# Wave attention in a decoder kernel: one candidate sample per position, and a tile's squeeze and output among the next tile's steps

### What does this kernel compute?

```python
sample_pos = centers[None, :, None] + stride_grid[None, None, :] * freq_avg[..., None] + phase_avg[..., None]
valid = (sample_pos >= 0) & (sample_pos < l)
idx = jnp.clip(sample_pos.astype(jnp.int32), 0, l - 1)
values = jnp.take_along_axis(x[:, :, None, :], idx[:, :, :, None], axis=1)
...
scores = qk[..., None] * rel * SCALE            # rel = |stride_grid| * freq_avg
env = jnp.exp(-rel / jnp.clip(decay_avg, 0.1, None)[:, :, None, None])
attn = jax.nn.softmax(scores_masked, axis=-1) * env * mask.astype(x.dtype)
attn = attn / (attn.sum(-1, keepdims=True) + 1e-08)
out = jnp.einsum('blhsd,blhs->blhd', values, attn).reshape(b, l, c)
se = jax.nn.sigmoid(jax.nn.silu(out @ w_se1 + b_se1) @ w_se2 + b_se2)
return jax.nn.silu((out * se) @ w_out)          # added to x
```

### What does the change do?

`spots` now finds one candidate for each position j (rounded up, held within the grid) and works on a pair of samples at a time; E holds one weight for each head, j and position, and `matrix` is one product E times flag, written to A. In the tile, `excite` and `residual` of the tile before stand among the steps of the current tile, and the orders on ScalarE and TensorE follow.

```diff
-        E = [st.sb(f"E{j}", [P, H, 2, P]) for j in range(2)]
+        E = [st.sb(f"E{j}", [P, H, P]) for j in range(2)]
@@ VectorE
-            def spots(m, t):
-                j = t % 2
-                f, ph = fpd[:, t, 0:1], fpd[:, t, 1:2]
-                ts(smp[j][:, 0, :], J, inv[:, t, 0:1], shift[:, t, :], ALU.mult, ALU.add)
-                ts(smp[j][:, 0, :], smp[j][:, 0, :], MAGIC, -MAGIC, ALU.add, ALU.add)
-                ts(smp[j][:, 1, :], smp[j][:, 0, :], 1.0, None, ALU.add)
-                ts(off[j][:, :, :], smp[j][:, :, :], f, cent, ALU.mult, ALU.add)
-                for k in range(2):
-                    last = dve.scalar_tensor_tensor(off[j][:, k, :], off[j][:, k, :], ph, J, ALU.add, ALU.subtract)
-                link(last)
-                stt(smp[j][:, :, :], smp[j][:, :, :], -1.0, smp[j][:, :, :], ALU.mult, ALU.max)
...
-                ts(flag[j][:, :, :], off[j][:, :, :], 0.0, None, ALU.is_ge)
-                stt(flag[j][:, :, :], off[j][:, :, :], 1.0, flag[j][:, :, :], ALU.is_lt, ALU.mult)
-                stt(flag[j][:, :, :], smp[j][:, :, :], float(NS // 2), flag[j][:, :, :], ALU.is_le, ALU.mult)
-                ts(smp[j][:, :, :], smp[j][:, :, :], f, near[:, t, :], ALU.mult, ALU.subtract)
...
-                dve.tensor_tensor(dist[j][:, :, :], smp[j][:, :, :], flag[j][:, :, :], ALU.mult).then_inc(s["dist_ready"], 1)
+            def spots(m, p):
+                pair = range(2 * p, 2 * p + 2)
+                at, where, hit, away = smp[p], off[p], flag[p], dist[p]
+                for k, t in enumerate(pair):
+                    last = dve.tensor_scalar(at[:, k, :], J, inv[:, t, 0:1], shift[:, t, :], ALU.mult, ALU.add)
+                link(last)
+                ts(at[:, :, :], at[:, :, :], MAGIC, MAGIC - NS // 2, ALU.add, ALU.max)
+                ts(at[:, :, :], at[:, :, :], MAGIC + NS // 2, -MAGIC, ALU.min, ALU.add)
+                for k, t in enumerate(pair):
+                    last = dve.tensor_scalar(where[:, k, :], at[:, k, :], fpd[:, t, 0:1], cent, ALU.mult, ALU.add)
+                link(last)
+                for k, t in enumerate(pair):
+                    dve.scalar_tensor_tensor(where[:, k, :], where[:, k, :], fpd[:, t, 1:2], J, ALU.add, ALU.subtract)
+                stt(at[:, :, :], at[:, :, :], -1.0, at[:, :, :], ALU.mult, ALU.max)
+                need(dve, "A_ready", m, T, 2 * p + 2 - T)
+                ts(hit[:, :, :], where[:, :, :], 0.0, None, ALU.is_ge)
+                for k, t in enumerate(pair):
+                    dve.tensor_scalar(at[:, k, :], at[:, k, :], fpd[:, t, 0:1], near[:, t, :], ALU.mult, ALU.subtract)
+                stt(hit[:, :, :], where[:, :, :], 1.0, hit[:, :, :], ALU.is_lt, ALU.mult)
+                need(dve, "E_ready", m, T, 2 * p + 2 - T)
+                dve.tensor_tensor(away[:, :, :], at[:, :, :], hit[:, :, :], ALU.mult).then_inc(s["dist_ready"], 1)
@@ matrix
-                tt(E[j][:, :, :, :].rearrange("p h k j -> p h (k j)"), E[j][:, :, :, :].rearrange("p h k j -> p h (k j)"),
-                   spread(flag[j][:, :, :].rearrange("p k j -> p (k j)"), 1, H), ALU.mult)
-                if t >= 2:
-                    dve.wait_ge(s["at_done"], count(m, 2 * T, 2 * (t - 1)))
-                dve.tensor_tensor(A[j][:, :, :], E[j][:, :, 0, :], E[j][:, :, 1, :], ALU.add).then_inc(s["A_ready"], 1)
+                need(dve, "at_done", m, 2 * T, 2 * (t - 1))
+                dve.tensor_tensor(A[j][:, :, :], E[j][:, :, :], spread(flag[t // 2][:, j, :], 1, H), ALU.mult)\
+                   .then_inc(s["A_ready"], 1)
@@ VectorE, tile
-            def tile(m, start_next=True):
                 spots(m, 0)
+                if previous:
+                    excite(before(m))
                 spots(m, 1)
+                matrix(m, 0)
+                if previous:
+                    residual(before(m))
+                matrix(m, 1)
                 sums(m)
-                for t in range(T):
-                    matrix(m, t)
-                    if t + 2 < T:
-                        spots(m, t + 2)
+                matrix(m, 2)
+                matrix(m, 3)
                 if start_next:
                     waves(after(m))
+                    samples(after(m), 0)
+                    samples(after(m), 1)
                 attended(m)
                 if start_next:
-                    samples(after(m), 0)
+                    samples(after(m), 2)
                 squeeze(m)
-                if start_next:
-                    samples(after(m), 1)
-                excite(m)
-                if start_next:
-                    samples(after(m), 2)
-                residual(m)
@@ ScalarE, tile (begin and finish are cut into three parts each; conditions for the first and last tile left out)
-                exps(m, 0)
-                for t in range(T):
-                    if t + 1 < T:
-                        exps(m, t + 1)
-                    copies(m, t)
-                    if t == 1 and start_next:
-                        begin(after(m))
-                if start_next:
-                    waves(after(m))
-                finish(m)
-                if start_next:
-                    samples(after(m))
+                exps(m, 0)
+                begin(after(m), 0)
+                exps(m, 1)
+                finish(before(m), 2)
+                copies(m, 0)
+                begin(after(m), 1)
+                exps(m, 2)
+                copies(m, 1)
+                begin(after(m), 2)
+                exps(m, 3)
+                waves(after(m))
+                copies(m, 2)
+                copies(m, 3)
+                finish(m, 0)
+                samples(after(m))
+                finish(m, 1)
@@ TensorE, tile (conditions left out in the same way; turn: the transposes of A; weigh: the products with A; project: the output product)
+                project(before(m))
+                turn(m, 0)
+                begin(after(m), 0)
+                turn(m, 1)
+                weigh(m, 0)
+                begin(after(m), 1)
+                turn(m, 2)
+                weigh(m, 1)
+                turn(m, 3)
+                weigh(m, 2)
+                weigh(m, 3)
+                squeeze_and_excite(m)
```

More of the change, by code:

```diff
@@ L3473, in wave_attention @@
     W3 = 3 * H
-    LINKS = 30 + 13 * T
+    LINKS = 51
     with ExitStack() as ctx:
@@ L3522, in after, with before, need @@
             return (m[0], m[1] + 1)
+        def before(m):
+            return (m[0], m[1] - 1)
+        def need(eng, sem, m, per, extra):
+            if m[0] is not None or count(m, per, extra) > 0:
+                eng.wait_ge(s[sem], count(m, per, extra))
         @block.sync
@@ L3593, in samples @@
                        .then_inc(s["e1_ready"], 1)
+                    need(dve, "E_ready", m, T, 0)
                     tt(slope[:, :, :], qk[:, :, :], spread(inv[:, :, 2], 2, H), ALU.subtract)
@@ L3600, in samples @@
                     tt(shift[:, :, 0], shift[:, :, 0], inv[:, :, 0], ALU.mult)
-                    ts(shift[:, :, 0], shift[:, :, 0], -0.5, None, ALU.add)
             def sums(m):
@@ L3609, in sums @@
                 link(dve.reciprocal(norm[:, :, :], norm[:, :, :]))
-            def spots(m, t):
-                j = t % 2
-                f, ph = fpd[:, t, 0:1], fpd[:, t, 1:2]
-                ts(smp[j][:, 0, :], J, inv[:, t, 0:1], shift[:, t, :], ALU.mult, ALU.add)
-                ts(smp[j][:, 0, :], smp[j][:, 0, :], MAGIC, -MAGIC, ALU.add, ALU.add)
-                ts(smp[j][:, 1, :], smp[j][:, 0, :], 1.0, None, ALU.add)
-                ts(off[j][:, :, :], smp[j][:, :, :], f, cent, ALU.mult, ALU.add)
-                for k in range(2):
-                    last = dve.scalar_tensor_tensor(off[j][:, k, :], off[j][:, k, :], ph, J, ALU.add, ALU.subtract)
-                link(last)
-                stt(smp[j][:, :, :], smp[j][:, :, :], -1.0, smp[j][:, :, :], ALU.mult, ALU.max)
-                if t >= 2:
-                    dve.wait_ge(s["A_ready"], count(m, T, t - 1))
-                ts(flag[j][:, :, :], off[j][:, :, :], 0.0, None, ALU.is_ge)
-                stt(flag[j][:, :, :], off[j][:, :, :], 1.0, flag[j][:, :, :], ALU.is_lt, ALU.mult)
-                stt(flag[j][:, :, :], smp[j][:, :, :], float(NS // 2), flag[j][:, :, :], ALU.is_le, ALU.mult)
-                ts(smp[j][:, :, :], smp[j][:, :, :], f, near[:, t, :], ALU.mult, ALU.subtract)
-                if t >= 2:
-                    dve.wait_ge(s["E_ready"], count(m, T, t - 1))
-                dve.tensor_tensor(dist[j][:, :, :], smp[j][:, :, :], flag[j][:, :, :], ALU.mult).then_inc(s["dist_ready"], 1)
@@ L3664, in residual, with tile @@
                 take_tile_stats(dve, chains[-1], core.x, core.stat, count(m, 1, 0), T, bn, mv, core.beat)
-            def tile(m, start_next=True):
+            def tile(m, previous=True, start_next=True):
                 spots(m, 0)
+                if previous:
+                    excite(before(m))
                 spots(m, 1)
+                matrix(m, 0)
```

(148 more changed lines are left out.)

### What does the profiler show before the change?

One profiled execution on the slowest core, in us unless ns is written; L12 is line 12 of the kernel. 1 busy time (PEld: TensorE's weight loads), 2 busy tenths in 40 slices (PEclk: granted clock), 3 DMA queues, 4 the chain that ended last, 5 costly groups with the idle time before them and its releaser, 6 DMA issues. The chain is left out here.

```text
span 9659.7 us, 170389 instructions
## 1 busy us (share of the span) xinstructions
PE 6865.9 (71%) x52410; PEld 4791.6 (50%) x52473; DVE 6208.6 (64%) x15784; ACT 4021.1 (42%) x11055; POOL 2097.1 (22%) x2888
## 2 busy tenths in 40 slices
PE   6989998998555557966162000777789879979998
PEld 4657775665334445742030000566556567766655
DVE  6764555665666667867866888477458733346665
ACT  5765554332333334443132000377568734432222
POOL 5862220000000002210001665155236500000000
PEclk9999999999555558978575555677799966689999
DMA  1000001222000000000012000000000000012223
GB/s 33 0 8 13 13 13 54 89 89 72 0 0 0 0 0 16 8 7 0 0 34 85 0 0 14 24 0 0 5 3 0 3 12 0 0 38 88 88 87 90
DMA packets 202949, 238.10 MB, mean 25 GB/s; under 512 B 52858, under 2 KB 116800, under 8 KB 201792
## 3 DMA queue, kind: packets, MB, share of 16 engines
q1 hardware_dynamic: 202398, 232.65, 7.9%
q10 hardware_dynamic: 290, 2.59, 0.1%
HBM read 205.75 MB, written 25.17 MB: 24 GB/s over the span
## 5 line engine op out<-in xcount | busy, mean ns | idle before, releaser
L2073 ACT ACTIVATE L_ffn_act<-L_ffn_g 128x512 f32<-128x512 f32 x608 | 363.0, 597 | 1202.6 <-PE L_ffn_u L2139 1172.1
L2137 PE MATMUL L_ffn_g<-L_ffn_xT,L_ffn_w_g 128*128 128x512 f32 x1344 | 709.3, 610 | 78.0 <-DVE L_ffn_hid L1976 76.9
L2096 PEld LDWEIGHTS L_ffn_y<-L_ffn_w_d,L_ffn_hid 128*128 128x128 f32 x4864 | 631.3, 192 | 247.1 <-issue 245.9
L3436 PE MATMUL L_attn_out_y<-L_attn_out_w_o,L_attn_out_ot 128*128 128x128 f32 x128 | 50.9, 501 | 894.0 <-ACT L_attn_out_ot L3425 894.0
L1971 DVE TENSOR_TENSOR L_ffn_act<-L_ffn_act,L_ffn_u 128x512 f32<-128x512 f32 x576 | 395.7, 687 | 419.6 <-ACT L_ffn_act L2073 369.7
L2096 PE MATMUL L_ffn_y<-L_ffn_w_d,L_ffn_hid 128*128 128x128 f32 x4864 | 643.4, 275 | 0.0
L2139 PE MATMUL L_ffn_u<-L_ffn_xT,L_ffn_w_u 128*128 128x512 f32 x1216 | 622.3, 593 | 0.0
L370 POOL TENSOR_TENSOR L_xattn_xn<-x_all,rstd_all 128x128 f32 (+1 forms) x64 | 25.5, 399 | 2145.0 <-ACT L_xattn_keys L474 2145.0
L3436 PEld LDWEIGHTS L_attn_out_y<-L_attn_out_w_o,L_attn_out_ot 128*128 128x128 f32 x128 | 32.0, 310 | 909.9 <-ACT L_attn_out_ot L3425 895.8
L1976 DVE TENSOR_TENSOR L_ffn_hid<-L_ffn_act,L_ffn_wb 128x512 f32<-128x512 f32 x576 | 398.6, 692 | 34.3 <-DVE L_ffn_act L1971 3.6
L3809 PE MATMUL L_attn_ptp<-ident,L_attn_A 128*128 128x128 f32 x512 | 125.6, 427 | 408.1 <-DVE L_attn_A L3642 408.1
(11 more groups left out here) (662 smaller groups left out, 19452.1 us busy)
## 6 DMA issues: line engine op xcount, KB each, us to landing
L_ffn_wb<-L_ffn_scratch SPq DMA_DIRECT2D x1024, 128.0 KB, 2.9
L_ffn_wb<-L_ffn_scratch SPq DMA_DIRECT2D x256, 64.0 KB, 2.1
L_xattn_kraw<-in_ctx_slots SPq DMA_DIRECT2D x64, 77.0 KB, 2.4
L_xattn_vmain<-in_ctx SPq DMA_DIRECT2D x128, 32.0 KB
L_xattn_vrest<-in_ctx SPq DMA_DIRECT2D x256, 6.5 KB
L_xattn_rzd<-L_xattn_rz SPq DMA_DIRECT2D x64, 64.0 KB, 1.9
L_attn_scratch_q<-L_attn_in_conv_q SPq DMA_DIRECT2D x16, 256.0 KB, 2.4
L_attn_scratch_k<-L_attn_in_conv_k SPq DMA_DIRECT2D x16, 256.0 KB, 2.8
```

The lines of the kernel that those rows point to most:

```text
L2073: act.activation(act_t[j][:, :], gp[j][:, :], ACT.Silu).then_inc(s["act_ready"], 1)
L2096: last = pe.matmul(yp[:, t, :], hid[j][:, t * P:(t + 1) * P], w["w_d"][:, k, :], start=(k == 0 and t == 0), stop=(gated and k == NCHK - 1) ...
L2137: last = pe.matmul(gp[j][:, :], w["w_g"][:, k, :], xT[p][:, :], start=True, stop=True)
```

### What were the times without the change?

| | before |
|---|---|
| time, median of 3 runs | 9594.07 us (9593.33 to 9678.95) |
| the profiled execution's own time | 9661.55 us |
| its span | 9659.7 us |
| VectorE busy, share of the span | 6208.6 us, 64% |
| TensorE busy | 6865.9 us, 71% |
| ScalarE busy | 4021.1 us, 42% |
| VectorE busy from 2,400 to 3,600 us, all in this stage | 808.3 of 1,200 us |
| TensorE busy there | 616.8 us |
| ScalarE busy there | 450.1 us |
| granted TensorE clock there | 0.50 |

### Faster or slower?

The kernel now needs 3.9% less time.

| | before | after |
|---|---|---|
| time, median of 4 runs | 9593.7 us | 9233.32 us (9232.08 to 9241.47) |
| ratio, with 95% interval | 1 | 0.9605 (0.9552 to 0.9658) |
| the profiled execution's own time and span | 9661.55, 9659.7 us | 9241.47, 9239.7 us |
| the stage in the profiled executions | 1255.7 us | 903.0 us |

A forecast was written before the change was run, and what follows sets the result against it. VectorE was taken to set the order in layer 1's attention. Saved work of 16.3 us plus 2.5 us of short waits, 18.8 us times 16 tiles, took 300 us off 9,594: 9,300 us predicted, range 9,195 to 9,390.

The forecast's parts named there:

- VectorE's saved work comes off the tile in full: Layer 1's attention, samples' candidates and masking: VectorE work falls from 31.8 to 15.5 us a tile, saving 16.3 us.
- the moved steps only cover short waits: Tile's end in layer 1's attention: squeeze, gate and output moved into the next tile cover short waits, 2.5 us.
- the long wait would stay at about 15 us: VectorE's 14.91 us wait ahead of the last sample's masking product stays, as projections still precede the last exponentials.
- TensorE would stay at the 1.2 GHz level: TensorE in layer 1's attention keeps the 1.2 GHz level, as when busy for 33.94 of 44 us.
- the rival of a lifted clock and a halved wait: Denser work lifts TensorE to 2.4 GHz, the long wait halves, another 115 us go; no separate chance given.
- the halved exponentials would take 3.3 us a sample, hidden: ScalarE's exponentials at half width: eight at 0.41 us, about 3.3 us a sample, hidden behind VectorE.
- The rival, two further waits of 15 us and 9,810 us: Interleaved engines add two 15 us waits a tile: 13.5 us longer, 216 us in all; slower by over 1%: 0.03.

### Why was the prediction right, and which terms were mis-sized?

The forecast was 9,300 us, from 300 us less, and the change took 360 us off. The main cause of the measured gain is that VectorE has less to do in the part of a tile that it paces, from the product with the normaliser to the next tile's second masking product. That part fell from 43.6 to 24.2 us, 19.4 us a tile in a loop of 16 tiles: VectorE's work in it fell by 8.6 us with the one candidate (37.15 to 28.59 us) and by 8.3 us more with the new order (to 20.31), and the rest is shorter waits. The part that TensorE paces, from there to the next normaliser product, fell from 33.7 to 30.5 us. The sum came near, but how it shares the gain between the candidate and the order was wrong, and that the two errors partly cancel is luck.

- **That VectorE's saved work comes off the tile in full: only together with the new order.** The prediction put 16.3 us a tile of VectorE work on the path. VectorE saved 17.2 us of busy time a tile (51.5 to 34.3, over twelve whole tiles), since a pair of samples takes 4.5 us and not the 5.3 us of its upper bound. But only half of that lies in the part that VectorE paces. With the candidate changed and the order left as it was, the stage lost 166 us, 10.6 us a tile, and VectorE's wait ahead of the last masking product grew from 14.9 to 19.1 us: the fourth sample's candidates and the last two masking products had been done while TensorE worked anyhow. And 1.5 of the 10.6 us are not saved work but a wait at the start of every second tile that is gone; the lines that the prediction was read from have it (17.9 us in all), and its sum leaves it out. The prediction took the whole of a tile's VectorE work for the path, although its own long wait said that a stretch of the tile was paced elsewhere. By itself this term was 10.6 us, not 16.3.
- **That the moved steps only cover short waits, worth 2.5 us: the work that they move was left out.** With the order alone, two candidates kept, the stage lost 99 us, 6.7 us a tile. On top of the candidate the order is worth 1089.9 less 903.0, 187 us of the stage, 12.1 us a tile. The small sums (3.1 us) and the first two parts of the next tile's samples (5.6 us) moved from the part that VectorE paces into TensorE's part, where the candidate had made room. The short waits themselves, all but the long one, fell from 7.8 to 3.5 us a tile, and 1.5 us of that is the wait at the start of every second tile; the other 2.8 us are near the 2.5 that were counted. So the candidate was put 5.7 us a tile too high and the order 9.6 us too low: 18.8 us forecast, 22.7 measured.
- **That the long wait would stay at about 15 us: right, 14.85 us, for a reason that does not carry it.** The cause that was given, the projections ahead of the last exponentials, held with the candidate alone as well, and there the wait was 19.1 us. It stayed at 14.85 because moved work took the place of the saved work: VectorE is busy for 14.0 us of TensorE's part, as it was for 14.4 before, and for 5.7 us with the candidate alone. Nor does the wait measure what is left to gain. With the last exponentials moved ahead of the projections' tanh it fell to 1.4 us, and the tile gained only 1.4 us, because TensorE was then busy for 28.8 of 29.05 us. With half of the projections' instructions left out (the bias products) the stage lost 104 us. So after the change TensorE holds that part.
- **That TensorE would stay at the 1.2 GHz level: right where it counts.** The granted clock was 0.50, that level, in TensorE's part of every tile, although the engine was busy for 29.0 of 30.5 us. The Trainium skill, in "TensorE: Matmul & The Clock Gate", "What's actually happening", says that the engine is throttled by default and that activity releases it; here the clock stayed at 0.50 in that part, and the measurement decides. In the part that VectorE paces the mean was 0.57 in 11 of 14 tiles, and the part took 24.2 us with it as without it. So the rival of a lifted clock and a halved wait did not happen; its gain, half of 14.91 us over 16 tiles, is 119 us and not the 115 that the prediction gave.
- **That the halved exponentials would take 3.3 us a sample, hidden: right in size, 3.18 us for eight, where it was 4.03.** The width halved and the time fell by a fifth. The Trainium skill, "ScalarE: Activation LUTs", "What ACT_TABLE_LOAD costs", gives an activation one element a cycle at 1.2 GHz on top of a fixed cost; the trace agrees, with 0.85 us less for eight times 128 elements, 0.83 ns each. They were not quite hidden: the last sample's stand in TensorE's part, and their 0.85 us and the 2.3 us of the smaller mask are about the 3.2 us by which that part shrank. They shorten it only with the new order: with the candidate alone that part stayed at 33.3 us, where TensorE idled 2.95 us for a copy queued behind the last exponentials on ScalarE. After the change TensorE has a sample's products to do at that time.
- **The rival, two further waits of 15 us and 9,810 us: did not happen.** After the change there is one new wait of some length, 2.1 us for the output's tanh, and those for the normaliser product (2.2 to 0.6) and the squeeze (2.1 to 0.4) are shorter. The rival's sum was a little off: two waits of 15 us less the 16.3 us saved are 13.7 us a tile, not 13.5.

The last exponentials before and after (start, us for all eight):

```profile
3003.67 4.03 ACT L3736 ACTIVATE L_attn_E<-L_attn_dist,L_attn_bias,L_attn_slope 128x256 f32<-128x256 f32 x8
```

```profile
2892.69 3.18 ACT L3745 ACTIVATE L_attn_E<-L_attn_dist,L_attn_bias,L_attn_slope 128x128 f32<-128x128 f32 x8
```

### What carries over to other kernels?

Before work saved on the busiest engine is counted, cut the loop where the pace passes from one engine to another, and count only what is saved in that engine's own part; what is saved in its wait comes back only if other work is moved there. Two edits of which one empties a stretch that waits anyhow and the other fills it can be worth more together than apart: here 10.6 and 6.7 us a tile apart, 22.7 together. A long wait tells who is late, not what its removal is worth; for that, look at how full the late engine is in that stretch.

### What did the runs show of the hardware that was not expected?

Before the change VectorE waited 2.98 us at the start of every second tile, that is once in each turn of the loop, for nothing that the profile shows:

```profile
2960.99 0.35 DVE L3546 TENSOR_SCALAR L_attn_sample<-L_attn_tables,L_attn_inverse,L_attn_shift 128x128 f32<-128x128 f32 x1 [2.98 <-issue]
```

With one candidate that wait is absent in either order, and with two candidates it is there in either order (2.3 to 2.6 us in the new one). The kernels also differ in what the instruction queue moved (transfers, MB, share). Before:

```profile
q14 instruction: 173, 1.42, 0.0%
```

After:

```profile
q14 instruction: 141, 1.16, 0.0%
```

With the candidate alone it was 1.16 MB and with the order alone 1.42 MB, so the wait is there in the two kernels that moved more; that the loading of instructions is the wait was not tried.

TensorE stayed at the 1.2 GHz level in a stretch of 29 us in which it was busy for 28.8 us. Elsewhere the granted clock rose for a while in some tiles and not in others of the same kernel: after the change, in the part that VectorE paces, and with the bias products left out, in TensorE's part too, to a mean of 0.58 (busy for 20.8 of 23.9 us). It bought next to nothing: the first of these parts took 24.2 us with it and without it, the second 23.9 and 24.0 us, where TensorE was busy for 20.8 instead of 22.3 us and waited the longer.

The bias products, whose stationary operand has one row, cost more than their share of the instructions: at a granted clock of 0.50 the projections took 10.2 us with them and 3.6 us without, for half the instructions.
